# Two engines' loops rotated: ScalarE begins its loop at place 31, VectorE at place 52 of an odd step

### What is the reference?

```python
y = silu(conv1x1(x, cv1_w))
a, bf = (y[:, :C], y[:, C:])
for i in range(N_BLOCKS):
    bf = bf + attention(bf, qkv_w[i], proj_w[i], pe_w[i])
    bf = bf + fmffn(bf, fc1_w[i], fc1_b[i], cw[i], fc2_w[i], fc2_b[i])
return silu(conv1x1(jnp.concatenate([a, bf], axis=1), cv2_w))
...
attn = jax.nn.softmax(jnp.einsum('bhdn,bhdm->bhnm', q, k) * SCALE, axis=-1)
out = jnp.einsum('bhdj,bhij->bhdi', v, attn).reshape(b, c, h, w)
out = out + dwconv3x3(v.reshape(b, c, h, w), pe_w)
return conv1x1(out, proj_w)
```

### Which lines change?

ScalarE's and VectorE's loops are cut elsewhere: steps 2 and 3 up to the turn place are written out, the loop body runs from the turn place of an odd step over the whole next even step to the turn place of the next odd step, and the rest of the last odd step follows the loop. The loop has one iteration fewer. The order of each engine's instructions is the same; TensorE, GpSimd and SyncE keep their loops.

```diff
+ACT_TURN, DVE_TURN = 31, 52
...
-    def run(eng, step, leave=None):
+    def run(eng, step, leave=None, turn=0):
...
-        with eng.Fori(1, PAIRS - 1) as q:
-            step(2 * q, q, 0, True, True, True, True, True)
-            step(2 * q + 1, q, 1, True, True, True, True, True)
+        if turn:
+
+            step(2, 1, 0, True, True, True, True, True)
+            step(3, 1, 1, True, True, True, True, True, hi=turn)
+            with eng.Fori(1, PAIRS - 2) as q:
+                step(2 * q + 1, q, 1, True, True, True, True, True, lo=turn)
+                step(2 * q + 2, q + 1, 0, True, True, True, True, True)
+                step(2 * q + 3, q + 1, 1, True, True, True, True, True, hi=turn)
+            q = PAIRS - 2
+            step(2 * q + 1, q, 1, True, True, True, True, True, lo=turn)
+        else:
+            with eng.Fori(1, PAIRS - 1) as q:
+                step(2 * q, q, 0, True, True, True, True, True)
+                step(2 * q + 1, q, 1, True, True, True, True, True)
...
-            def step(j, q, s, attn, post, prep, early, ffn):
+            def step(j, q, s, attn, post, prep, early, ffn, lo=0, hi=CHUNKS * HEADS):
                 for c in range(CHUNKS):
                     hf, m = divmod(c, NT)
                     for h in range(HEADS):
+                        if not lo <= HEADS * c + h < hi:
+                            continue
...
-            run(act, step, leave)
+            run(act, step, leave, turn=ACT_TURN)
...
-            run(dve, step, leave)
+            run(dve, step, leave, turn=DVE_TURN)
```

### What does the profiler show before the change?

The page is one execution under the profiler, slowest core; times in us unless marked ns, Lnnn a source line. Parts: engine busy times, 40 slices in busy tenths (PEclk is TensorE's granted clock), DMA queues, the critical chain, the costliest instruction groups (busy, mean ns, idle before and its releaser), DMA issues.

```text
span 4947.6 us, 70526 instructions
## 1 busy us (share of the span) xinstructions
PE 4194.0 (85%) x17522; PEld 1494.0 (30%) x17522; DVE 3821.2 (77%) x4911; ACT 3719.8 (75%) x6655; POOL 2379.4 (48%) x3621
## 2 busy tenths in 40 slices
PE   3798788888898888889889888988988888898887
PEld 1233222332232233223323322322332332233234
DVE  7895487878888887887888788787878878787732
ACT  1221398888888888888888888888888888888842
POOL 6300005436544743654574365456437445643754
PEclk9898799999999999999999999999999999999988
DMA  5324323112121211222122121211312121121135
GB/s 208 138 116 176 92 48 65 34 28 43 27 46 27 39 35 25 48 52 40 33 35 38 24 46 27 40 33 32 67 26 46 27 39 33 25 46 26 21 143 201
DMA packets 128912, 283.50 MB, mean 57 GB/s; under 512 B 31088, under 2 KB 37744, under 8 KB 121712
## 3 DMA queue, kind: packets, MB, share of 16 engines
q1 hardware_dynamic: 128624, 280.95, 23.6%
HBM read 189.76 MB, written 91.10 MB: 57 GB/s over the span
## 4 chain that ended last, share of the span: by engine, by line
PE 39%; issue 19%; DVE 16%; ACT 10%; POOL 3%; DVEq 1%; ACTq 1%; DMA 0%; POOLq 0%; SPq 0%
PE pv_ps L1501 9%; PE bank L1469 8%; PE max_ps L1516 8%; PE s_ps L1487 7%; DVE neg_max L1270 6%; ACT max_ps L1203 5%; ACT prob L1193 3%; DVE att L1308 2%; PE bank L1451 2%; PE bank L1423 2%; DVE hid L1351 1%; PE bank L1443 1%; ACT hid L1180 1%; POOL z L1098 1%; DVE max_rest L1278 1%
## 5 line engine op out<-in xcount | busy, mean ns | idle before, releaser
L1270 DVE TENSOR_REDUCE neg_max<-max_ps 128x1 f32<-128x1024 f32 x1536 | 1868.4, 1217 | 449.2 <-PE max_ps L1516 401.4
L1193 ACT ACTIVATE prob<-s_ps 128x512 f32<-128x512 f32 x3072 | 1761.2, 614 | 527.9 <-PE s_ps L1487 480.4
L1203 ACT ACTIVATE max_ps<-max_ps,neg_max 128x1024 f32<-128x1024 f32 x1536 | 1696.1, 1104 | 86.0 <-DVE neg_max L1270 84.1
L1487 PE MATMUL s_ps<-q_st,k_st 99*128 99x512 bf16 x3072 | 1219.3, 401 | 111.1 <-ACT prob L1193 101.2
L1516 PE MATMUL max_ps<-k_st,q_st 96*128 96x512 bf16 x3072 | 981.2, 403 | 237.5 <-ACT max_ps L1203 210.4
L1501 PE MATMUL pv_ps<-prob,v_t 128*32 128x512 f32 x6144 | 877.4, 645 | 1.0 <-ACT prob L1193 1.0
L1098 POOL TENSOR_TENSOR z<-tmp 128x256 f32<-128x256 f32 x144 | 101.0, 727 | 1453.0 <-DVE tmp L1359 1451.2
L1487 PEld LDWEIGHTS s_ps<-q_st,k_st 99*128 99x128 bf16 x3072 | 302.4, 99 | 1145.8 <-ACT prob L1193 890.9
L1046 POOL TENSOR_TENSOR tmp<-hid 128x512 f32<-128x512 f32 (+1 forms) x288 | 324.6, 1180 | 592.1 <-ACT hid L1180 577.7
L1308 DVE SCALAR_TENSOR_TENSOR att<-v,w_pe,att 128x496 f32<-128x496 f32 (+3 forms) x768 | 592.0, 771 | 0.1
L1469 PE MATMUL bank<-z,w_fc 128*128 128x256 f32 (+3 forms) x2304 | 516.4, 359 | 46.9 <-DVE v L1336 24.8
(11 more groups left out here) (125 smaller groups left out, 3842.4 us busy)
## 6 DMA issues: line engine op xcount, KB each, us to landing
parts_scratch<-parts SPq DMA_DIRECT2D x48, 768.0 KB, 3.6
q_st<-parts_scratch SPq DMA_DIRECT2D x288, 128.0 KB, 6.8
k_st<-parts_scratch SPq DMA_DIRECT2D x288, 128.0 KB, 7.2
xa<-in_x SPq DMA_DIRECT2D x32, 1024.0 KB, 7.8
norm<-inv_scratch SPq DMA_DIRECT2D x384, 64.0 KB, 2.0
x_scratch<-xa SPq DMA_DIRECT2D x16, 1024.0 KB, 4.1
x<-x_scratch SPq DMA_DIRECT2D x12, 1024.0 KB, 5.5
fc_freq_scratch<-fc_f SPq DMA_DIRECT2D x3, 3072.0 KB, 9.8
```

The source lines that it names most:

```text
L1193: nc.scalar.activation(prob[c % 2][:, h, :], s_ps[i % 2][:], ACT.Exp).then_inc(prob_ready, 1)
L1203: nc.scalar.activation(max_ps[unit % 2][:], max_ps[unit % 2][:], ACT.Exp, bias=neg_max[:, odd, unit:unit + 1], accum_out=row_sum[:, odd, u ...
L1270: nc.vector.tensor_reduce(neg_max[:, odd, unit:unit + 1], max_ps[unit % 2][:], op=ALU.max, axis=AX.X, negate=True).then_inc(max_ready, 1)
L1487: nc.tensor.matmul(s_ps[i % 2][:], k_st[u][0:KS, h, P * m:P * m + P], q_st[u][0:KS, h, HALF * hf:HALF * hf + HALF], start=True, stop=True) ...
```

### How long did it take before?

| what | value |
|---|---|
| profiled execution, its time | 4949.37 us |
| its span | 4947.6 us |
| TensorE busy | 4194.0 us (85%) |
| VectorE busy | 3821.2 us (77%) |
| ScalarE busy | 3719.8 us (75%) |
| GpSimd busy | 2379.4 us (48%) |
| chain that ended last | PE 39%, issue 19%, DVE 16%, ACT 10%, POOL 3% |
| the two projection matmuls of line 1423 in an odd step (start 2069.81) | 1.03 us |

### What was predicted before the run?

A tight TensorE, ScalarE and VectorE exchange bounds the kernel; 2.9 us saved less 2.3 added over 21 iterations gives some 13 us, 17 with part of ScalarE's jump hidden among FFN matmuls: 4940 us, 8 in 10 between 4912 and 4964.

### Faster or slower?

Run time went up by 0.85%.

The changed kernel takes 5001.95 us (median of 4 runs, 4995.72 to 5005.28) against 4955.61 us before: a ratio of 1.0085, 95% interval 1.0073 to 1.0098. It is slower by 46 us, 2.2 us in each of the loop's 21 iterations. Its profiled execution has a span of 4993.9 us.

What follows compares the result with a forecast made beforehand.

Steps and rivals of the forecast that it cites:

- VectorE's jump at place 52: Odd step, place 52: reduction would end near 2143.6, its exponential starts at 2142.55, so ScalarE loses about 1.05 us.
- the idle times at the even step's head: Even step's head: ScalarE idle 1.99 us and VectorE 1.94 us, 19 times each, read as the jump to the loop's start.
- the move saves 2.9 us per pair at the head: Even step's head: 1.99 us of coinciding jumps and 0.95 us of ScalarE waiting for scores go, 2.9 us per iteration.
- the 1.03 us of the forecast: Odd step's head, no gap ahead: the two projection matmuls take 1.03 us, against 2.07 us at the even head.
- ScalarE's jump at place 31: Odd step, place 31: probabilities start about 2.0 us later, scores wait for the first, so TensorE loses about 1.25 us.
- The sum: Whole loop: 2.9 saved less 2.3 added, 0.6 us less in each of 21 iterations, some 13 us.
- strongest way to the other side: Places 31 and 52 hide nothing: 1.1 us more per iteration, 4979 us; slower by over 0.2% given 0.20.

### Why was the prediction wrong?

The main cause of the slowdown is VectorE's jump at place 52: it lies behind a read-out for which the engine has just waited 5.76 us, instead of ahead of it, and so costs 2.9 us per pair. With VectorE's loop begun one place earlier, at 51, ahead of that read-out, and all else as changed, the kernel took 4921.92 us, 37 us faster than before; with the change as made it took 5001.95 us, 46 us slower.

- **That the idle times at the even step's head are the loop's jumps: right.** ScalarE and VectorE each stood idle there for nearly 2 us once per pair; both times vanish with the jumps, and the idle time turns up where the jumps now are.
- **That the move saves 2.9 us per pair at the head (1.99 us of idle and 0.95 us of slow matmuls): too much.** The first exponential of an even step comes 2.09 us sooner in comparison, and the slow projection matmuls are gone (1.12 instead of 2.07 us; an odd step's pair before the change takes 1.12 us in the timeline as well, and the 1.03 us of the forecast are its share of the chain of waits). But by the tenth place the saving is no larger, 2.25 us in the changed kernel and 1.71 us with VectorE at 51, as ScalarE then waits for VectorE's maxima (0.28 and 0.85 us in one pair of the changed kernel).
- **That ScalarE's jump at place 31 costs 1.25 us: twice too much.** It cost 0.6 us, since it starts while an earlier exponential is still waiting to run: only 1.2 us of its 2.6 us are idle time, and TensorE waits 0.34 us for ScalarE behind it in one pair of the trace.
- **That VectorE's jump at place 52 costs 1.05 us: this is the step that failed.** It cost 2.92 us. Two things were missed. First, the idle time seen at the head was carried over as if it were the whole jump. At the head the jump began before the last copy ran; at place 52 it begins only once the awaited read-out has started, so 2.40 us of the jump's 2.8 are idle time and the next maximum comes that much later. Second, TensorE then waits 1.73 us for ScalarE, and its granted clock falls to the lower level behind that (4.1 us per pair between places 50 and 63, none there before), as it had behind the old loop head: value matmuls 1.80 instead of 1.06 us, and ScalarE waits another 0.97 and 0.30 us. The forecast took the slow stretch off at the head and did not ask whether the new gap would bring one back.
- **The sum.** 2.9 saved less 2.3 added, 0.6 us faster per pair, became 2.2 us slower. Compared place by place in the profiled executions it is 2.4 us slower, 3.0 us off the forecast: 1.9 of them at place 52 and 1.1 in a stretch that stays open (below), while the smaller saving at the head (0.7) and the cheaper jump at place 31 (0.6) cancel. By the same count the kernel would without the open stretch still be 1.3 us per pair slower. The forecast's strongest way to the other side, that neither new place hides anything and two separate jumps of 2.0 us replace one common loss of 2.9 us, had the sign and half the reason: place 52 hid little, but place 31 hid most. Nor are jumps apart worse as such: apart, with VectorE's hidden, they gave the fastest kernel measured.

ScalarE's move by itself, VectorE's jump left at the head, made the kernel 7 us faster (4952.13 us); VectorE's move to place 52 by itself made it 36 us slower (4994.71 us).

One part stays open. Between the tenth place of an even step and place 30 of the next odd step the changed kernel loses 1.1 us per pair with the same instructions and no jump, and with VectorE alone moved it gains 1.5 us there. The time at TensorE's lower clock in places 10 to 63 of the even step goes the same way (17.6 us per pair as changed, 14.8 before, 12.3 with VectorE alone). What makes it longer or shorter there, no run isolated.

### What carries over to other kernels?

A hardware loop's jump is an instruction at a place in the order, and it can run while its engine waits, but only if it stands ahead of the waiting instruction: put it just before the longest wait of the iteration, not just behind it. Price it by the time from the branch to the next instruction, not by the idle time seen at one place, part of which earlier work may have covered. And ask of any new gap whether TensorE's granted clock will fall behind it, as it did here behind a wait of 1.73 us.

### What was not expected of the hardware?

The jump costs the engines very different times. In the trace's records of the kernel before, TensorE's branch at 2150.97 is followed by its next sequencer instruction 0.27 us later. ScalarE's branch at 2151.99 and VectorE's at 2151.79 let the copy or exponential queued ahead of them start afterwards, and their next sequencer instructions come only at 2154.58 and 2154.62: 2.6 and 2.8 us. The chain of waits of the kernel before shows ScalarE's:

```profile
2151.99 0.04 ACTq L870
2152.03 0.28 issue
2152.31 0.20 ACT max_ps L1203
2152.52 0.49 ACT prob L1193
2153.01 1.58 issue
2154.58 0.06 ACTq L870
```

Over all jumps of this loop the kernel before shows 2.49 to 3.21 us on ScalarE and 2.79 to 3.56 us on VectorE, the changed kernel 2.39 to 2.69 and 2.76 to 3.05 us; TensorE's take 0.27 to 0.28 us. Nor is it the engine alone: in the short loops of the same kernel, of 15 to 234 recorded instructions a turn against 492 and 378 here, ScalarE and VectorE jump back in 0.19 to 0.34 us.

The trace's DMA packets show what goes on meanwhile. This is the queue "instruction" in the kernel before from 2151 to 2155 us, over both jumps (packets, MB, share of 16 engines):

```profile
q14 instruction: 2, 0.02, 1.7%
```

These two packets start at 2152.79 and 2152.93, 1.0 and 0.9 us behind the branches, and end at 2153.38 and 2153.44, some 1.2 us before the engines go on. It is so in every jump of these loops, 82 in all: two packets where both engines jump together, in the kernel before, and one inside each jump of the changed kernel. None of TensorE's 42 jumps has one inside.

The Trainium skill, page "Runtime: NRT & Kernel Launch", section "Instruction fetch mechanics", says that a taken branch whose target isn't among the instructions held makes the engine fetch them by DMA first, and that TensorE holds four times as many. The trace agrees: 2.4 to 3.6 us with a packet of the instruction queue inside on ScalarE and VectorE, 0.27 to 0.28 us without one on TensorE.
